# Gate row of an AdaLN block moved behind the first key product, with the second query two scores later and the gate weights loaded earlier

## Chip, cores and metric

The kernel runs on all 8 cores of one Trainium2 chip. Each core takes 128 of the 1024 tokens; no data passes between the cores. The metric is the device time in microseconds of the slowest core.

## What is computed

A transformer block with adaptive layer norm and a mixture of experts. From a condition vector `c` a matrix `wmod` gives six rows per batch: shift, scale and gate for the attention (`sa`, `ca`, `ga`) and for the experts (`sb`, `cb`, `gb`).

```python
mod = (_silu(L0_c) @ L0_wmod).reshape(L0_c.shape[0], 6, 1, -1)
sa, ca, ga, sb, cb, gb = (mod[:, 0], mod[:, 1], mod[:, 2], mod[:, 3], mod[:, 4], mod[:, 5])
ga = (2 * (ga >= 0) - 1) * jnp.maximum(jnp.abs(ga), 0.25)
gb = (2 * (gb >= 0) - 1) * jnp.maximum(jnp.abs(gb), 0.25)
h = _layernorm(x, axis=-1) * (1 + ca) + sa
x = x + ga * _L0_attn_ref(h, L0_attn_Wqkv, L0_attn_Wout)
h = _layernorm(x, axis=-1) * (1 + cb) + sb
x = x + gb * _L0_ffn_ref(h, ...)
```

The input is 2 x 512 tokens of width 256. The attention has 16 heads of 128. The experts are 64 with 96 hidden units each; every token takes the 8 with the largest router logits. All is float32.

## The kernel before

A core holds its 128 own tokens and, as keys, the 512 tokens of its batch. Heads go in four groups (`HG`) of four (`GH`). Keys and values are never formed: the query of a group is multiplied by its key weights ("key product", `query_key`, line 1015), giving `qk`, and the scores are `qk` times the normalised tokens; the probabilities mix the tokens (`mixing`), and the value and output weights come after that. Most products that decide accuracy run as three passes over a high and a low half (`three_pass`, line 961): ScalarE writes the high half of an operand from PSUM, VectorE the low half as the difference.

All order is written out by hand, one instruction stream for each engine, with semaphores between them. TensorE's stream around the change is lines 1156 to 1184: the first query, transposes of the tokens, `query_key(0)`, `query(1)`, `scores(0, 0..2)`, `query_key(1)`, `scores(0, 3)`, then two matmuls that give the first gate row (`gate_row_part`, line 986, into PSUM bank 6), then for each head of group 0 a transposition of its probabilities (`transpose_probs`, line 1046) and the scores of the same head of group 1, then `query(2)` and `mixing(0)`. In the profile a float32 matmul has two records.

What these steps wait for: `query(1)` for its weights `wqk` (semaphore `wq_loaded`) and for ScalarE's copy of the first query, as both queries use bank 6. `query_key(g)` for `q_copy(g)`, which writes `q_t`. `scores(0, 0)` for the low half of the keys and, before each half of `qk`, for that half of `qk_lo` (line 729). `transpose_probs(0, j)` for the normalised probabilities of GpSimd (line 402), and for j = 0, 1 also for the two halves of `qk_lo(1)`, whose banks it takes over; for j = 2, 3 for `pt_lo` of head j - 2 (line 746). `scores(1, j)` for the exponents of head j of group 0. `query(2)` waits for the copy of the gate row out of bank 6.

```python
if g < HG - 1 and j < 2:

    pe.wait_ge(qk_lo_done, DC * (g + 1) + j + 1)
elif g < HG - 1:

    pe.wait_ge(pt_lo_done, g * GH + j - 1)
```

ScalarE's stream there: `qk_high(0)`, `q_copy(1)`, the high half of the tokens, three exponents, `qk_high(1)`, the fourth exponent, then `pt_high` and the exponents of group 1 in turn. VectorE's: the low halves of the keys, `qk_low(0)`, the maxima with the inverses of the row sums, `qk_low(1)` ahead of the fourth maximum, the copy of the gate row (`copy_gate`, line 770), then `pt_low` of each head with the maxima of group 1; in the first two turns of this the gate is clamped in four steps (lines 774 to 788). GpSimd multiplies the output weights by the clamped gate (`scale_output`, line 409) and later takes their low half (`output_low`, line 417), for which `output` on TensorE waits.

Loads are issued by SyncE on one queue, in the order of lines 363 to 393: tokens and shift weights, first query weights in two halves, first key weights, second query and key weights (`load_wqk(1)`), the gate weights (256 KB), the router, the first value and output weights, and so on. An issue can wait for an event of TensorE: `load_wqk(2)` waits for the first query and first key product, `load_wqk(3)` for the second ones.

Of the kernel before, what the change touches and what calls it, by code (L numbers as in the profile page):

```python
# [51 lines left out]
def build_program():  # L52
# [17 lines left out]
    with ctx:  # L70
# [128 lines left out]
        gate_b_bank = bank[3]  # L199
        v_half_bank = (bank[6], bank[0])  # L200
        gate_bank, up_bank, ht_bank, down_bank, logit_bank = bank[0:2], bank[2:4], bank[4:6], bank[6], bank[7]
        shift_bank, scale_bank, gate_a_bank = wide_bank[1], (head_bank, bank[3]), head_bank
        tail_bank = (logit_bank, gate_bank[0])


# [87 lines left out]
        @block.sync  # L293
        def _(sp):
            def load_wq(g):
                if g >= 2:

                    sp.wait_ge(q_ready, g - 1)
                sp.dma_start(wqk[g % 2][:, 0, :], wqk_in[g, 0]).then_inc(wq_loaded[g % 2], 16)

            def load_wq_half(c):
                half = slice(c * GH * P, (c + 1) * GH * P)
                sp.dma_start(wqk[0][:, 0, half], wqk_in[0, 0, :, half]).then_inc((wq_half_loaded, wq_loaded[0])[c], 16)

            def load_wk(g):
                if g >= 2:

                    sp.wait_ge(qk_ready, DC * (g - 1))
                sp.dma_start(wqk[g % 2][:, 1, :], wqk_in[g, 1]).then_inc(wk_loaded[g % 2], 16)

            def load_wqk(g):
                load_wq(g)
                load_wk(g)

            def load_wvo(g):
                if g >= 2:

                    sp.wait_ge(v_ready, g - 1)
                    sp.wait_ge(wo_lo_done, g - 1)
                sp.dma_start(wvo[g % 2][:].rearrange("p a b -> p (a b)"), wvo_in[g]).then_inc(wvo_loaded[g % 2], 16)  # L320

            def load_gate_up(n):
                place = n % PLACES
                if n >= PLACES:

                    sp.wait_ge(gate_ready, place + 1)
                    sp.wait_ge(up_ready, place + 1)
                elif n >= 9:

                    sp.wait_ge(o_done, HG)  # L330
                elif n >= 7:

                    sp.wait_ge(s_ready, HEADS)
                elif n >= EARLY:

                    sp.wait_ge(qk_ready, DC * HG)
                sp.dma_start(gu[place][:].rearrange("p a b -> p (a b)"),
                             experts_in[n, :, 0:GU_PARTS * PART]).then_inc(gu_loaded[place], 16)

            def load_down(n):  # L340
                place = n % PLACES
                if n >= PLACES:

                    sp.wait_ge(down_done, place + 1)
                elif n >= 8:

                    sp.wait_ge(o_done, HG)
                elif n >= 7:

                    sp.wait_ge(s_ready, HEADS)  # L350
                elif n >= EARLY:

                    sp.wait_ge(qk_ready, DC * HG)
                sp.dma_start(down[place][:], experts_in[n, :, DOWN * PART:PARTS * PART]).then_inc(down_loaded[place], 16)

            def load_experts(n):
                load_gate_up(n)
                load_down(n)

            def load_wmod(dst, first, last, loaded):  # L360
                sp.dma_start(dst.rearrange("p m c d -> p m (c d)"), wmod_in[first:last + 1].rearrange("m p n -> p m n")).then_inc(loaded, 16)

            sp.dma_start(x_own[:], x_in[:, 0:DIM]).then_inc(x_own_loaded, 16)
            load_wmod(wmod_shift_a[:], SHIFT_A, SHIFT_A, wmod_shift_loaded)
            sp.dma_start(x_rest[:, 0:KT - 2, :].rearrange("p t d -> p (t d)"),
                         x_in[:, DIM:(KT - 1) * DIM]).then_inc(x_mid_loaded, 16)
            sp.dma_start(x_rest[:, KT - 2, :], x_in[:, (KT - 1) * DIM:KT * DIM]).then_inc(x_last_loaded, 16)
            for c in range(DC):
                load_wq_half(c)
            load_wk(0)  # L370
            load_wqk(1)
            sp.dma_start(wmod_gate_a[:].rearrange("p c d -> p (c d)"), wmod_in[GATE_A]).then_inc(wmod_gate_loaded, 16)
            sp.dma_start(router_w[:].rearrange("p c e -> p (c e)"), router_in).then_inc(router_loaded, 16)
            load_wvo(0)
            load_wqk(2)
            load_wvo(1)
            load_experts(0)
            load_experts(1)
            load_wqk(3)
            for n in range(2, EARLY):  # L380
                load_experts(n)
            load_wvo(2)
            load_wvo(3)
            for n in range(EARLY, 7):
                load_experts(n)

            sp.wait_ge(pt_ready, GH * (HG - 1))
            load_wmod(wmod_b[:], SHIFT_B, GATE_B, wmod_b_loaded)
            load_experts(7)
            load_gate_up(8)  # L390
            load_down(8)
            for n in range(9, EG):
                load_experts(n)
            for half in range(DC):
                cols = slice(half * P, (half + 1) * P)
                sp.wait_ge(y_done, half + 1)
                sp.dma_start(y_out[:, cols], y[:, cols]).then_inc(stored, 16)
            sp.wait_ge(stored, 32)
# [96 lines left out]
        def _(act):  # L495
            def q_copy(g):
                act.wait_ge(q_ready, g + 1)
                if g > 0:

                    act.wait_ge(qk_ready, DC * g)  # L500
                nc.scalar.activation(q_t[:], head_bank[:], ACT.Copy, scale=SCALE).then_inc(q_copied, 1)
# [10 lines left out]
            def exponent(g, j):  # L512
                col = g * GH + j
                act.wait_ge(max_done, col + 1)
                if g >= 2:

                    act.wait_ge(pt_ready, (g - 2) * GH + j + 1)
                nc.scalar.activation(probs[g % 2][:, j, :], score_bank(j)[:], ACT.Exp, bias=neg_max[:, col:col + 1],  # L518
                                     accum_out=row_sum[:, col:col + 1]).then_inc(exp_done, 1)
# [81 lines left out]


            qk_high(0)
            q_copy(1)
            act.wait_ge(xn_done, KT)
            nc.scalar.activation(xn_hi[:], xn[:], ACT.Copy).then_inc(xn_hi_done, 1)
            for j in range(3):
                exponent(0, j)
            qk_high(1)
            exponent(0, 3)  # L610
            for g in range(HG):
# [88 lines left out]
        def _(dve):  # L700
# [35 lines left out]
            def maximum(g, j):  # L736
                col = g * GH + j
                dve.wait_ge(s_ready, col + 1)
                nc.vector.tensor_reduce(neg_max[:, col:col + 1], score_bank(j)[:], AX_X, ALU.max, negate=True).then_inc(max_done, 1)  # L739
# [74 lines left out]


            qk_low(0)
            maximum(0, 0)
            maximum(0, 1)
            invert(0, 0)
# [3 lines left out]
            maximum(0, 3)  # L823
            invert(0, 2)
            invert(0, 3)
            copy_gate(0, gate_a_bank[:, 0:DIM])
            for g in range(HG):
                for j in range(GH):
                    pt_low(g, j)
# [130 lines left out]
        def _(pe):  # L960
# [28 lines left out]
            def query(g):  # L989
                pe.wait_ge(wq_loaded[g % 2], 16 * (g // 2 + 1))  # L990
                if g < 3:

                    pe.wait_ge(q_copied, g)
                else:

                    pe.wait_ge(o_lo_done, g - 2)
                if g == 2:
                    pe.wait_ge(rows_copied, 1)
                for j in range(GH):
                    for c in range(DC):  # L1000
                        last = nc.tensor.matmul(head_bank[:, j * P:(j + 1) * P], wq_of(g, c, j), h_own[:, c, :],  # L1001
                                                start=(c == 0), stop=(c == DC - 1))
                last.then_inc(q_ready, 1)
# [157 lines left out]
                    if t == KT - 1:  # L1161
                        last.then_inc(xt_ready, 1)
            query_key(0)
            query(1)
            for j in range(3):
                scores(0, j)
            query_key(1)
            scores(0, 3)
            pe.wait_ge(wmod_gate_loaded, 16)
            for c in range(DC):  # L1170
                last = gate_row_part(gate_a_bank, wmod_gate_a[:], c)
            last.then_inc(rows_ready, 1)
            for g in range(HG - 2):
                for j in range(GH):
                    transpose_probs(g, j)
                    scores(g + 1, j)
                query(g + 2)
                mixing(g)

                if g > 0:  # L1180
                    output(g - 1, LATE_HEADS, o_hi_done, o_lo_done, g)
                value(g)
                query_key(g + 2)
                output(g, EARLY_HEADS, o_hi_done, o_lo_done, g + 1)
# [155 lines left out]
```

## Time and profile before

| what | us |
|---|---|
| three timed runs | 156.57, 158.11, 175.96 |
| their median | 158.11 |
| the profiled execution | 156.46 |
| its span (slowest core, first to last instruction) | 154.9 |
| spans of its eight cores | 153.7 to 154.9 |
| granted TensorE clock, all cores | 1.000 |

The profile is of one execution and shows the slowest core, core 4; the trace has all eight. Times in the timeline count from the start of the core's span. The numbers of the prediction are in this execution's time.

### The profile page before, as it was taken

How to read it: one execution, taken by the hardware profiler on the slowest of the kernel's cores; microseconds unless marked ns; L12 is line 12 of the kernel's file. 1: busy time of each engine (PE TensorE's matmuls, PEld its weight loads, DVE VectorE, ACT ScalarE, POOL GpSimd, SP SyncE). 2: the span in 40 equal slices, each digit the busy share in tenths (PEclk: the TensorE clock that was granted, in tenths of full speed). 3: DMA queues.
4: the chain of work that ended last, by engine and by line, in shares of the span. 5: the costliest groups of instructions: out<-in, count | busy, mean ns of one | idle time of the engine just before them, and what ended most of it. 6: DMA issues, size and time to landing. Idle time of an engine off the chain costs nothing.

```text
span 154.9 us, 3293 instructions; the slowest of 8 cores (153.7 to 154.9 us)
## 1 busy us (share of the span) xinstructions
PE 149.3 (96%) x951; PEld 135.3 (87%) x951; DVE 103.3 (67%) x228; ACT 98.8 (64%) x175; POOL 69.6 (45%) x54
## 2 busy tenths in 40 slices
PE   6898899999999999999999999999999999999994
PEld 3586888888898889988898898999999999999993
DVE  0356255892057711567249947499999999999963
ACT  3537355669475696756778255896888987746320
POOL 2120093489999599999999300095000000000040
PEclk9999999999999999999999999999999999999999
DMA  5798999999996000399997003999999500000001
GB/s 47 220 308 283 341 318 337 320 325 344 331 339 271 4 6 0 89 352 311 242 319 281 3 2 89 279 305 325 330 336 342 244 4 0 0 0 4 0 2 34
DMA packets 8337, 29.77 MB, mean 192 GB/s; under 512 B 1024, under 2 KB 1664, under 8 KB 7808
## 3 DMA queue, kind: packets, MB, share of 16 engines
q1 hardware_dynamic: 8032, 29.30, 59.2%
q10 hardware_dynamic: 288, 0.26, 0.5%
q8 instruction: 8, 0.13, 0.3%
q14 instruction: 9, 0.07, 0.2%
HBM read 29.43 MB, written 0.13 MB: 191 GB/s over the span
## 4 chain that ended last, share of the span: by engine, by line
PE 88%; DMA 7%; SPq 2%; issue 1%; DVE 0%; DVEq 0%
PE bank L1232 7%; PE bank L1233 7%; PE bank L1241 7%; DMA wqk<-wqk 7%; PE bank L965 5%; PE bank L963 5%; PE bank L964 5%; PE bank L1075 5%; PE bank L1074 5%; PE bank L1081 5%; PE bank L1055 5%; PE bank L1097 4%; PE bank L1001 4%; PE bank L1027 3%; PE bank L1260 3%; PE bank L1261 3%
## 5 line engine op out<-in xcount | busy, mean ns | idle before, releaser
L721 DVE TENSOR_TENSOR gu_lo<-gu,we_hi 128x768 fp32r<-128x768 f32 x24 | 26.2, 1096 | 0.0
L563 ACT ACTIVATE we_hi<-gu 128x768 fp32r<-128x768 f32 x32 | 25.3, 845 | 0.0
L1232 PE MATMUL bank<-we_hi,h_hi 128*128 128x384 f32 x64 | 22.8, 356 | 0.0
L1233 PE MATMUL bank<-gu_lo,h_hi 128*128 128x384 f32 x64 | 21.6, 338 | 0.0
L492 POOL TENSOR_TENSOR down<-down,gates 128x768 f32<-128x768 f32 x1 | 1.8, 1835 | 41.3 <-DVE down_lo L726 41.3
L406 POOL TENSOR_TENSOR probs<-probs,row_inv 128x512 f32<-128x512 f32 x16 | 16.3, 1046 | 4.7 <-DVE row_inv L744 4.7
L1241 PE MATMUL bank<-we_hi,h_lo 128*128 128x384 f32 x64 | 16.4, 338 | 0.0
L906 DVE SCALAR_TENSOR_TENSOR hidden<-bank,routing,silu_g 128x96 f32<-128x96 f32 x64 | 15.6, 301 | 1.0 <-ACT silu_g L682 1.0
L518 ACT ACTIVATE probs<-bank,neg_max 128x512 f32<-128x512 f32 x16 | 11.0, 687 | 8.2 <-DVE neg_max L739 8.2
L748 DVE TENSOR_TENSOR pt_lo<-bank,pt_hi 128x512 fp32r<-128x512 f32 x16 | 10.7, 687 | 7.3 <-ACT pt_hi L526 7.2
L675 ACT ACTIVATE ht_hi<-bank 128x384 fp32r<-128x384 f32 x15 | 7.4, 493 | 12.8 <-PE bank L1252 12.7
L428 POOL TENSOR_TENSOR gu_lo<-gu,we_hi 128x768 fp32r<-128x768 f32 x8 | 14.6, 1849 | 0.0
L739 DVE TENSOR_REDUCE neg_max<-bank 128x1 f32<-128x512 f32 x16 | 11.0, 688 | 4.2 <-PE bank L965 4.2
L963 PE MATMUL bank<-keys_hi,qk_hi 128*128 128x512 f32 x32 | 13.8, 430 | 0.0
L1074 PE MATMUL bank<-pt_hi,xn_hi 128*128 128x512 f32 x32 | 12.7, 398 | 0.0
L965 PE MATMUL bank<-keys_hi,qk_lo 128*128 128x512 f32 x32 | 12.6, 394 | 0.0
L570 ACT ACTIVATE down_hi<-down 128x768 fp32r<-128x768 f32 x15 | 12.6, 845 | 0.0
L964 PE MATMUL bank<-keys_lo,qk_hi 128*128 128x512 f32 x32 | 12.5, 392 | 0.0
L1075 PE MATMUL bank<-pt_hi,xn_lo 128*128 128x512 f32 x32 | 12.5, 391 | 0.0
L526 ACT ACTIVATE pt_hi<-bank 128x512 fp32r<-128x512 f32 x16 | 9.2, 598 | 5.1 <-PE bank L1055 5.1
L1232 PEld LDWEIGHTS bank<-we_hi,h_hi 128*128 128x128 f32 x64 | 12.0, 188 | 0.4 <-issue 0.3
L1233 PEld LDWEIGHTS bank<-gu_lo,h_hi 128*128 128x128 f32 x64 | 12.1, 189 | 0.0
(147 smaller groups left out, 362.6 us busy)
## 6 DMA issues: line engine op xcount, KB each, us to landing
gu<-experts SPq DMA_DIRECT2D x16, 768.0 KB, 14.1
down<-experts SPq DMA_DIRECT2D x16, 384.0 KB, 14.7
wvo<-wvo SPq DMA_DIRECT2D x4, 1024.0 KB, 10.1
wqk<-wqk SPq DMA_DIRECT2D x7, 512.0 KB, 11.0
wmod_b<-wmod SPq DMA_DIRECT2D x1, 768.0 KB, 9.9
wqk<-wqk SPq DMA_DIRECT2D x2, 256.0 KB, 6.9
wmod_scale_a<-wmod ACTq DMA_DIRECT2D x1, 256.0 KB, 5.5
wmod_shift_a<-wmod SPq DMA_DIRECT2D x1, 256.0 KB, 5.3
```

Of the source, the lines that this page charges most:

```text
L406: nc.gpsimd.tensor_tensor(probs[g % 2][:, j, :], probs[g % 2][:, j, :], row_inv[:, col:col + 1].broadcast_to([P, SEQ]), ALU.mult).then_inc ...
L563: nc.scalar.activation(we_hi[n % EARLY][:, part, :], gu[n % PLACES][:, part, :], ACT.Copy).then_inc(we_hi_done[part], 1)
L721: nc.vector.tensor_tensor(gu_lo[n % PLACES][:, part, :], gu[n % PLACES][:, part, :], we_hi[n % EARLY][:, part, :].bitcast(F32), ALU.subtra ...
L906: nc.vector.scalar_tensor_tensor(out=hidden[n % 2][:, part], in0=up_bank[n % 2][:, part], scalar=routing[:, ex:ex + 1], in1=silu_g[n % 2][ ...
L963: nc.tensor.matmul(dst, hi, moving_hi, start=start, stop=False)
L964: nc.tensor.matmul(dst, hi, moving_lo, start=False, stop=False)
L965: return nc.tensor.matmul(dst, lo, moving_hi, start=False, stop=stop)
L1074: nc.tensor.matmul(wide_bank[c][:], xn_hi[:, k, d], hi, start=(k == 0), stop=False)
L1075: nc.tensor.matmul(wide_bank[c][:], xn_lo[:, k, d], hi, start=False, stop=False)
L1232: nc.tensor.matmul(bank_cols, h2_hi[:, c, :], we_hi[n % EARLY][:, part, cols], start=(c == 0), stop=False)
L1233: nc.tensor.matmul(bank_cols, h2_hi[:, c, :], gu_lo[n % PLACES][:, part, cols], start=False, stop=False)
L1241: last = nc.tensor.matmul(bank_cols, h2_lo[:, c, :], we_hi[n % EARLY][:, part, cols], start=False, stop=(c == DC - 1))
```

## The change

The gate row's product moves from behind `scores(0, 3)` to directly behind `query_key(0)`, and goes to bank 3 in place of bank 6. `query(1)` moves from there to behind `scores(0, 1)`. The wait for the copied gate row moves from `query(2)` to ahead of `scores(0, 3)`, which writes bank 3. ScalarE's `q_copy(1)` moves behind two exponents. VectorE copies the gate row right behind `qk_low(0)`; the clamp stays where it was. The gate weights are issued before `load_wqk(1)` in place of behind it.

```diff
-        shift_bank, scale_bank, gate_a_bank = wide_bank[1], (head_bank, bank[3]), head_bank
+        shift_bank, scale_bank, gate_a_bank = wide_bank[1], (head_bank, bank[3]), bank[3]
...
             load_wk(0)
+            sp.dma_start(wmod_gate_a[:].rearrange("p c d -> p (c d)"), wmod_in[GATE_A]).then_inc(wmod_gate_loaded, 16)
             load_wqk(1)
-            sp.dma_start(wmod_gate_a[:].rearrange("p c d -> p (c d)"), wmod_in[GATE_A]).then_inc(wmod_gate_loaded, 16)
...
             qk_high(0)
-            q_copy(1)
             act.wait_ge(xn_done, KT)
             nc.scalar.activation(xn_hi[:], xn[:], ACT.Copy).then_inc(xn_hi_done, 1)
-            for j in range(3):
-                exponent(0, j)
+            exponent(0, 0)
+            exponent(0, 1)
+            q_copy(1)
+            exponent(0, 2)
             qk_high(1)
...
             qk_low(0)
+            copy_gate(0, gate_a_bank[:, 0:DIM])
             maximum(0, 0)
...
             invert(0, 3)
-            copy_gate(0, gate_a_bank[:, 0:DIM])
...
-                if g == 2:
-                    pe.wait_ge(rows_copied, 1)
...
             query_key(0)
-            query(1)
-            for j in range(3):
-                scores(0, j)
-            query_key(1)
-            scores(0, 3)
             pe.wait_ge(wmod_gate_loaded, 16)
             for c in range(DC):
                 last = gate_row_part(gate_a_bank, wmod_gate_a[:], c)
             last.then_inc(rows_ready, 1)
+            scores(0, 0)
+            scores(0, 1)
+            query(1)
+            scores(0, 2)
+            query_key(1)
+            pe.wait_ge(rows_copied, 1)
+            scores(0, 3)
```

## Rows read from the trace of the kernel before

**Rows 1.** Page: span, and the chain that ended last by engine
```profile
span 154.9 us, 3293 instructions; the slowest of 8 cores (153.7 to 154.9 us)
...
PE 88%; DMA 7%; SPq 2%; issue 1%; DVE 0%; DVEq 0%
```

**Rows 2.** Cores: span in us, granted TensorE clock
```profile
core 0: 153.7 us, clock 1.000
...
core 4: 154.9 us, clock 1.000
...
core 7: 154.5 us, clock 1.000
```

**Rows 3.** Core 4: products and the chain's transfer; last, core 5
```profile
12.88 2.00 PE L1027 MATMUL bank<-q_t,wqk 128*128 128x128 f32 x16
...
15.88 2.02 PE L1001 MATMUL bank<-h_own,wqk 128*128 128x128 f32 x16 [1.00 <-DMA wqk<-wqk]
...
21.86 1.95 PE L1027 MATMUL bank<-q_t,wqk 128*128 128x128 f32 x16
...
4.65 10.99 DMA wqk<-wqk
...
14.96 2.02 PE L1001 MATMUL bank<-h_own,wqk 128*128 128x128 f32 x16 [0.84 <-DMA wqk<-wqk]
```

**Rows 4.** TensorE, timeline of core 0: start us, us, engine, line
```profile
12.91 2.02 PE L1027 MATMUL bank<-q_t,wqk 128*128 128x128 f32 x16 [0.18 <-ACT q_t L501]
14.77 1.95 PE L1001 MATMUL bank<-h_own,wqk 128*128 128x128 f32 x16
16.47 0.48 PE L963 MATMUL bank<-keys_hi,qk_hi 128*128 128x512 f32 x1
16.79 0.39 PE L964 MATMUL bank<-keys_lo,qk_hi 128*128 128x512 f32 x1
...
17.25 0.40 PE L963 MATMUL bank<-keys_hi,qk_hi 128*128 128x512 f32 x1
...
20.67 1.95 PE L1027 MATMUL bank<-q_t,wqk 128*128 128x128 f32 x16
...
23.84 1.03 PE L987 MATMUL bank<-wmod_gate_a,silu_c 128*128 128x256 f32 x4
24.70 0.60 PE L1055 MATMUL bank<-ident,probs 128*128 128x128 f32 x4
...
28.36 0.60 PE L1055 MATMUL bank<-ident,probs 128*128 128x128 f32 x4
```

**Rows 5.** Transfers in windows: cores 0, 7 (second query) and 4 (gate)
```profile
wqk<-wqk SPq DMA_DIRECT2D x1, 512.0 KB, 9.2
...
wqk<-wqk SPq DMA_DIRECT2D x1, 512.0 KB, 9.7
...
wmod_gate_a<-wmod SPq DMA_DIRECT2D x1, 256.0 KB, 11.7
```

**Rows 6.** ScalarE and VectorE in the timeline of core 0
```profile
12.16 0.60 ACT L501 ACTIVATE q_t<-bank 128x512 f32<-128x512 f32 x1 [1.63 <-PE bank L1011]
...
14.92 0.75 DVE L732 SCALAR_TENSOR_TENSOR qk_lo<-bank,cols_a,qk_hi 128x512 fp32r<-128x512 f32 x1 [0.23 <-ACT qk_hi L509]
...
15.82 0.75 DVE L732 SCALAR_TENSOR_TENSOR qk_lo<-bank,cols_a,qk_hi 128x512 fp32r<-128x512 f32 x1
...
23.18 0.75 DVE L732 SCALAR_TENSOR_TENSOR qk_lo<-bank,cols_a,qk_hi 128x512 fp32r<-128x512 f32 x1 [1.48 <-ACT qk_hi L509]
...
26.27 0.59 ACT L526 ACTIVATE pt_hi<-bank 128x512 fp32r<-128x512 f32 x1
...
26.96 0.69 DVE L748 TENSOR_TENSOR pt_lo<-bank,pt_hi 128x512 fp32r<-128x512 f32 x1
...
28.70 0.68 DVE L748 TENSOR_TENSOR pt_lo<-bank,pt_hi 128x512 fp32r<-128x512 f32 x1
```

**Rows 7.** GpSimd in the timeline of core 0
```profile
39.13 4.68 POOL L422 TENSOR_TENSOR wo_lo<-wvo,wo_hi 128x1024 fp32r<-128x1024 f32 x2
```

## The prediction

> **What bounds the kernel now.** I read the page first. The span is 154.9 us; the chain that ended last is 88% TensorE and 7% transfers [rows 1], and the page names one transfer there, wqk<-wqk. So what counts is TensorE's order of work, and each gap in it. Around the span lie 156.46 - 154.9 = 1.56 us, which I keep.
>
> Next the cores. Core 4 sets the end with 154.9 us, core 7 has 154.5, and the other six lie from core 0's 153.7 up to 154.3 [rows 2]. The reader should note how flat this is: a change that helps one core shows only down to the next.
>
> Then TensorE's records of core 4 beside core 0. On core 4 the second query (line 1001) starts 1.00 us late, released by the transfer of its weights [rows 3]. On core 0 it starts at 14.77, right behind the first key product (12.91), with no wait [rows 4]. The landings agree: the second query's weights were issued at 4.65 and took 10.99 us on core 4, so they landed at 15.64 [rows 3]; on core 0 they landed 9.2 us after an issue at 4.34, at 13.5, and on core 7 at 4.32 + 9.7 = 14.0 [rows 5]. Only cores 4 and 5 have this wait, 1.00 and 0.84 us [rows 3]; a transfer's row gives the microseconds from issue to landing, the issue times are SyncE's in the timeline. Measured from the start of the first key product, the rest of the span is 153.7 - 12.91 = 140.8 us on core 0 and 154.9 - 12.88 = 142.0 on core 4: the wait accounts for nearly all of the difference. So before any edit: two cores have this gap, and it is worth 1.2 us at most.
>
> **The change part by part.** I work it on core 0, which has no wait, and carry it over.
>
> *Gate row moved forward.* Its four matmuls (two products) stand from 23.84 to 24.70, 0.86 us [rows 4]. It leaves that place and costs the same 0.86 us behind the first key product. By itself this is zero.
>
> *The first scores now come before their operands.* Before, the second query covered 16.47 - 14.77 = 1.70 us. Now only the gate row's 0.86 stands there: TensorE is free for scores(0,0) at 14.77 + 0.86 = 15.63. They need qk_lo, whose first half VectorE writes from 14.92 to 15.67 and the second from 15.82 to 16.57 [rows 6]. From VectorE's end to TensorE's start about 0.15 us pass (ScalarE's q_t copy ends at 12.16 + 0.60 = 12.76, the key product starts at 12.91 [rows 4, 6]). So the first half starts at 15.82 (0.19 late); its three matmuls take 17.25 - 16.47 = 0.78, so the second half would start at 16.60 and gets its operand at 16.72 (0.12 late). Sum 0.31 us of new idle. Bounds: 0.0 if the handover were free and the gate row ran long, 0.5 if both handovers are longer; I take 0.31. The keys' low half is done at 14.70 in VectorE's timeline and does not count.
>
> *Query placed two scores later.* The query costs the same 1.70 us, but the run of scores is now cut once more. The first score matmul after a query is followed 0.32 us later by the next (16.47 to 16.79 [rows 4]), others 0.23: add 0.10. Its wait for weights goes: it now starts at 16.72 + 0.70 + 1.36 = 18.78, while the latest landing, core 4's 15.64, is delayed by the 256 KB of gate weights ahead of it to some 16.5 (the first key weights had landed there at 12.3, so 512 KB took 3.3 us at worst; half of that on top of 15.64 gives 17.3 as the upper end). Both lie before 18.78, so the 1.00 and 0.84 us vanish on cores 4 and 5.
>
> Second key product: after scores(0,2), as before. It needs q_t: the query ends at 20.48, the copy takes 0.60 and before ended 17.47 - 14.77 = 2.70 after the query's start, so 21.48, and the key product starts at 20.48 + 1.46 = 21.94. Hidden with 0.4 to spare. Ahead of the copy on ScalarE now stand two exponents; each follows its maximum by 0.1, and the second maximum ends 0.27 + 0.69 us after scores(0,1), at 19.74, its exponent at 20.5: also done. In sum the second key product moves from 20.67 to 20.67 + 0.86 + 0.31 + 0.10 = 21.94, by 1.27.
>
> *Where the gate row stood there is now no cover.* From the second key product on, ScalarE and VectorE keep their distances: the exponent of score 2, then qk_hi, then qk_lo, whose first half ends at 23.18 + 0.75 = 23.93, 3.26 after the key product's start [rows 6]. scores(0,3) end 23.84 - 20.67 = 3.17 after it; before, the gate row held the first transpose to 4.03. Now the transpose is late by its wait for qk_lo: 3.26 + 0.15 = 3.41. So 0.62 of the 0.86 are got back at once. The third transpose waits for the first pt_lo, which ends at 26.96 + 0.69 = 27.65 [rows 6], 6.98 after the key product's start; with 0.15 that is 7.13, against 3.41 + 2 x 1.83 = 7.07: 0.06 more. The fourth, by the same reading (28.70 + 0.68, 8.71 + 0.15 = 8.86), finds TensorE at 8.95: free. What is left of the gain is 28.36 - 20.67 - 7.13 = 0.56.
>
> *VectorE's gate copy* (0.42 at 26.57) moves to just behind qk_lo, where VectorE is idle until its first maximum. The wait for it ahead of scores(0,3) is long over. At the old place pt_lo started at 26.96, 0.1 after its pt_hi (26.27 + 0.59 = 26.86 [rows 6]), so the copy was not what held it: nothing gained, and at most 0.05. The gate's clamp stays in place, and with it GpSimd's scaling. GpSimd's first low half of the output weights ends at 39.13 + 2.34 = 41.47, TensorE asks for it at 43.12 [rows 7]: 1.65 us spare, of which 0.56 are used. Beyond this I find no later anchor: each later load and product is released by TensorE's own progress.
>
> *Loads.* Gate weights between first key and second query weights: 256 KB and one issue of 0.48 us. On SyncE the issue of query weights 3 waits for the second query, now 20.5 instead of 16.7; that load landed at 35 us and is used at the fourth query, past 51 us. Nothing. The gate weights landed at 5.93 + 11.7 = 17.6 on core 4 [rows 5]; in their new place they come between 12.3 and 15.7, I take the middle, 14.0, against a need at 14.74. On core 7 between 12.2 and 14.0, against 15.40. So no wait, thin on core 4.
>
> On core 4 the loads landed in the order of issue, at 15.64 [rows 3] and 17.6 [rows 5]. The Trainium skill (DMA: Bandwidth & Descriptors, Queues, rings and completion order) says each DMA engine takes descriptors in ring order, but that a copy spread over several engines completes when the last of them does, so that completion is not first-in-first-out per issuing engine. By that rule the gate weights may come later than the middle; this is rival 2.
>
> **Sum.** Without the wait: 1.27 - 0.56 = +0.71 us. Core 4: the key product stood 21.86 - 12.88 = 8.98 after the first one and will stand 9.03 after it; 0.05 - 0.56 = -0.51, span 154.4. Core 5 likewise about 153.6. Core 7: 154.5 + 0.7 = 155.2, the new slowest; cores 1 and 6 155.0. Slowest against slowest: 155.2 - 154.9 = +0.3 us, so 155.2 + 1.56 = 156.8. The shown median is 158.11; one of its three readings, 175.96, is far off, 156.57 is next to the profiled 156.46. My number is on the scale of these two. About 2% (3 us) is what can be told from no change.
>
> **Rivals.**
> 1. *The late weights decide, so it gets faster.* If in most executions some core is held up and is the slowest, the slowest gains 0.5, and up to 0.9 if the new waits are smaller than I read: 156.46 - 0.6 = 155.9. For: core 4 is the slowest here. Against: its lead is only 0.4 over core 7, which has no wait.
> 2. *Slower: gate weights arrive late.* TensorE works in order, so scores and all behind them stand still. If they land where the second query's weights did (15.7 on core 4) the row starts 1.0 late: core 4 gets 155.4, 0.2 over the forecast. It decides from 0.8 us late on core 4 (154.4 + 0.8 = 155.2), and at once on core 7; at a landing halfway to the next load (core 4's next is 17.0, so 16.3, 1.6 late) the end is 156.0 and the time 157.6.
> 3. *VectorE becomes the bound.* From pt_lo on it has no idle time to speak of (its records start at 26.96, 27.57, 27.89, 28.09 and 28.70, each when the one before ends; first and last of the five in [rows 6]); if the transposes stick to it on each of four turns, the 0.56 is lost: 155.7, time 157.3. Against: the fourth transpose has 0.1 to spare by the reading above.
> 4. *The query still waits on its weights*, that is, the change does not do what it says: they would have to land 3 us later than now. Time about 157.
>
> **How the numbers follow.** Forecast 60%, rival 1 17%, rival 2 12%, rival 3 8%, rival 4 3%. All lie within 1.2 us of 156.46. The range goes down to 155.6 (rival 1 with the smaller waits), and up to 158.4: the third shown reading 158.11, an ordinary execution as far as I see, plus 0.3. No case reaches 3 us either way; I leave 3% for faster and 4% for slower for readings that scatter, 93% for within.
>
> **What would show it.** Right: no DMA wait ahead of line 1001 on any core; scores(0,0) waiting on qk_lo for 0.2, then 0.1; first key product to second about 9.0 us on every core; first transpose 3.4 behind the second key product, third 7.1; the cores' spans less their key product's start all alike, 141.5. Wrong: a DMA ahead of line 987; 8.6 or less between the key products (handovers hidden); a second key product that waits on q_t; transposes further apart than 1.83.

## The result and the profile after

The changed kernel is slower by a little: its time stands to that of before at 1.0038 (95% interval 1.0021 to 1.0055), which on 156.4 us is 0.6 us (0.3 to 0.9). The medians of 20 runs are 156.90 after and 156.43 before; the three runs shown with the profile had a median of 158.11, so two of those three were no typical ones. The difference is well under the 2% that the prediction took as the least that can be told. Executions that ran clearly longer, with some cores at a lower granted clock, are left out of all ratios and spans; in the runs e5 to e8 below, two or all four of cores 0 to 3 ran at 0.86 in every execution, of before too, so no times are given for these runs, and they are read on cores 4 to 7, which ran at 1.00.

The page of the profile after, span and chain by engine:

```profile
span 155.2 us, 3293 instructions; the slowest of 8 cores (153.3 to 155.2 us)
...
PE 91%; DMA 5%; SPq 1%; issue 1%; DVE 0%; DVEq 0%
```

Against [rows 1] the transfers' share has fallen from 7% to 5% and TensorE's has risen from 88% to 91%, and the span is longer. The chain loses less to transfers, and more on TensorE has come in its place. Core 0's TensorE in the timeline shows it (start, duration, engine, line; line numbers are off by one against before):

```profile
13.67 2.02 PE L1026 MATMUL bank<-q_t,wqk 128*128 128x128 f32 x16
...
15.53 1.03 PE L988 MATMUL bank<-wmod_gate_a,silu_c 128*128 128x256 f32 x4
16.59 0.47 PE L964 MATMUL bank<-keys_hi,qk_hi 128*128 128x512 f32 x1
...
17.48 0.47 PE L964 MATMUL bank<-keys_hi,qk_hi 128*128 128x512 f32 x1
...
18.24 0.40 PE L964 MATMUL bank<-keys_hi,qk_hi 128*128 128x512 f32 x1
...
19.62 1.95 PE L1000 MATMUL bank<-h_own,wqk 128*128 128x128 f32 x16
...
22.78 1.95 PE L1026 MATMUL bank<-q_t,wqk 128*128 128x128 f32 x16
...
26.19 0.63 PE L1054 MATMUL bank<-ident,probs 128*128 128x128 f32 x4
...
29.91 0.63 PE L1054 MATMUL bank<-ident,probs 128*128 128x128 f32 x4
...
33.60 1.95 PE L1000 MATMUL bank<-h_own,wqk 128*128 128x128 f32 x16
```

Read it against [rows 4]. First key product to second: 22.78 - 13.67 = 9.11 us, before 7.76. Second key product to first transpose: 26.19 - 22.78 = 3.41, before 4.03. To the third: 7.13, before 7.69. There is no wait on line 1000 here or on any other core. VectorE in the same timeline, which ends the two waits:

```profile
15.69 0.75 DVE L733 SCALAR_TENSOR_TENSOR qk_lo<-bank,cols_a,qk_hi 128x512 fp32r<-128x512 f32 x1
...
25.30 1.41 DVE L733 SCALAR_TENSOR_TENSOR qk_lo<-bank,cols_a,qk_hi 128x512 fp32r<-128x512 f32 x2 [1.49 <-ACT qk_hi L509]
29.07 0.69 DVE L749 TENSOR_TENSOR pt_lo<-bank,pt_hi 128x512 fp32r<-128x512 f32 x1 [0.33 <-ACT pt_hi L526]
```

The first half of qk_lo ends at 15.69 + 0.75 = 16.44 and the first scores start 0.15 later, at 16.59; TensorE was through with the gate row at 15.53 + 0.86 = 16.39. pt_lo ends at 29.76 and the third transpose starts at 29.91, again 0.15 later. So the two handovers of the forecast are there. The cores of the profile after (span, granted clock), and core 1's first key product:

```profile
core 0: 155.2 us, clock 1.000
core 1: 153.3 us, clock 1.000
...
11.68 2.02 PE L1026 MATMUL bank<-q_t,wqk 128*128 128x128 f32 x16 [0.17 <-ACT q_t L501]
```

Core 0's first key product starts at 13.67, core 1's at 11.68. From there to the end core 0 needs 141.5 us and core 1 141.6; all eight lie within 141.5 to 141.8. Before, cores without the transfer's wait needed 140.8 to 141.0. That is the whole effect on one core: on average 0.77 us more without a wait, about 0.4 less with one of 1.0 (142.0 before). What is left between the cores is where they start.

### The profile page after: what moved, and what is told of

Its sections match the earlier page's. It is cut to its first block, busy times and chain, and to the rows that moved or that the text cites. A ratio compares the mean times of both kernels' runs of the same rounds, so it can differ in the third digit from the quotient of the medians.

```text
span 155.2 us, 3293 instructions; the slowest of 8 cores (153.3 to 155.2 us)
## 1 busy us (share of the span) xinstructions
PE 150.5 (97%) x951; PEld 135.3 (87%) x951; DVE 103.3 (67%) x228; ACT 98.6 (64%) x175; POOL 69.7 (45%) x54
## 4 chain that ended last, share of the span: by engine, by line
PE 91%; DMA 5%; SPq 1%; issue 1%; DVE 0%; DVEq 0%
PE bank L1233 7%; PE bank L1234 7%; PE bank L1242 7%; PE bank L964 5%; DMA wqk<-wqk 5%; PE bank L966 5%; PE bank L965 5%; PE bank L1073 5%; PE bank L1074 5%; PE bank L1054 5%; PE bank L1026 5%; PE bank L1080 5%; PE bank L1096 4%; PE bank L1000 3%; PE bank L1261 3%; PE bank L1262 3%
## 5 line engine op out<-in xcount | busy, mean ns | idle before, releaser
L749 DVE TENSOR_TENSOR pt_lo<-bank,pt_hi 128x512 fp32r<-128x512 f32 x16 | 10.7, 687 | 7.6 <-ACT pt_hi L526 7.5
L676 ACT ACTIVATE ht_hi<-bank 128x384 fp32r<-128x384 f32 x15 | 7.4, 492 | 12.8 <-PE bank L1253 12.7
L964 PE MATMUL bank<-keys_hi,qk_hi 128*128 128x512 f32 x32 | 13.9, 435 | 0.0
## 6 DMA issues: line engine op xcount, KB each, us to landing
wqk<-wqk SPq DMA_DIRECT2D x7, 512.0 KB, 10.5
```

The lines of the kernel that those rows point to most:

```text
L964: nc.tensor.matmul(dst, hi, moving_hi, start=start, stop=False)
```

## The experiments

All eight cores of each profile were read in the same way. The columns: K0-K1 from first to second key product, K1-T0 and K1-T2 from the second one to the first and third transpose, K0-Q2 from the first key product to the third query, each in us on cores without a transfer's wait; then the ratio to before in the job of the run. A job is a set of kernels that were timed together, before among them; e1 to e4 are one, e5 to e8 one, e9 to e12 one. Times of different jobs are less comparable: the mean span of cores 4 to 7 of before was 154.12, 153.85 and 154.14 in the three.

```
kernel                        K0-K1  K1-T0  K1-T2  K0-Q2  ratio (95%)
before                        7.76   4.03   7.69   19.10
the change                    9.11   3.41   7.13   19.93  1.0038 (1.0021 to 1.0055)
e1  before again              7.76   4.03   7.68   19.10  0.9991 (0.9966 to 1.0015)
e2  load order alone          7.75   4.03   7.68   19.09  1.0067 (1.0048 to 1.0087)
e3  gate row alone            8.61   3.41   7.13   19.43  1.0025 (1.0003 to 1.0046)
e4  query alone               9.11   4.03   7.69   20.45  1.0076 (1.0056 to 1.0097)
e9  change + exponent later   9.12   3.16   6.82   19.60  1.0054 (1.0024 to 1.0084)
e10 gate row + exponent later 8.63   3.16   6.82   19.12  1.0016 (0.9993 to 1.0039)
e11 query's weights in halves 7.75   4.03   7.69   19.09  0.9998 (0.9968 to 1.0027)
e12 e10 and e11 together      8.64   3.16   6.83   19.13  0.9995 (0.9964 to 1.0026)
```

From the rows of the change, e1 and e3, the change's 0.83 us up to the third query (19.93 - 19.10) splits in two: 0.33 come with the gate row alone (e3), and the other 0.50 with the second query's later place on top of it.

**e1, before again.** No edit.

> The kernel before, unchanged. Theory A (the slowest core mostly has no or a short wait for the second query's weights): over the executions the slowest core's span is mostly 154.2 to 154.7, below the 154.9 of the profiled execution that the forecast started from, so that adding 0.7 us to a core without the wait gives the measured +0.6. Theory B (the wait for the weights sets the end as a rule): the slowest core's span is 154.9 or more in most executions. In the profile a core without that wait spends 140.8 us from its first key product to its end.

The slowest core's span was at the median 154.8 over nine executions of this run and 154.7 over 22 of before in the same job. Of the 31, 17 lie within theory A's 154.2 to 154.7, and 14 at 154.8 or more. So 154.9 was a little high, but not rare, and this run does not decide between the theories. The profile has waits on three cores, 0.4 to 1.2 us of K0-K1. Core 2, the slowest (154.7), has one; core 6 has none, starts late and ends close behind (154.4):

```profile
13.19 2.01 PE L1027 MATMUL bank<-q_t,wqk 128*128 128x128 f32 x16
15.70 1.46 PE L1001 MATMUL bank<-h_own,wqk 128*128 128x128 f32 x11 [0.51 <-DMA wqk<-wqk]
...
13.67 2.02 PE L1027 MATMUL bank<-q_t,wqk 128*128 128x128 f32 x16 [0.18 <-ACT q_t L501]
15.53 1.73 PE L1001 MATMUL bank<-h_own,wqk 128*128 128x128 f32 x14
```

**e2, load order alone.**

```diff
             load_wk(0)
+            sp.dma_start(wmod_gate_a...)
             load_wqk(1)
-            sp.dma_start(wmod_gate_a...)
```

> Only the gate weights' load is moved ahead of the second query's. Theory A: the second query's weights land 0.6 to 1.2 us later and the wait ahead of the second query appears on most cores, 0.3 to 1.0 us, and the time rises by 0.3 to 0.8 us. Rival C (the load order costs nothing): no core waits that did not before, time the same within 0.2 us. First key product to second: 7.8 us without wait, up to 8.8 with it.

1.0067, 1.05 us slower: more than expected. The mean over all cores' spans rose by 0.5 us (154.08 to 154.59) and the slowest by 1.05. Waits stand on three cores and not on most, but core 4's is 1.60 us:

```profile
16.88 2.02 PE L1001 MATMUL bank<-h_own,wqk 128*128 128x128 f32 x16 [1.60 <-DMA wqk<-wqk]
```

That core's K0-K1 is 9.59, and it sets the end (155.8). Rival C is out: the load order alone costs about as much as the whole change or more (the two intervals overlap), and needs the query's later place or the gate row in front of it as a cover.

**e3, gate row alone.** As the change, but on TensorE

```diff
             last.then_inc(rows_ready, 1)
+            query(1)
             scores(0, 0)
             scores(0, 1)
-            query(1)
             scores(0, 2)
```

and ScalarE's q_copy(1) back ahead of the tokens' high half.

> Gate row, its copy and its load as in the change, second query left ahead of all scores. Theory A: no idle time ahead of the first scores, 8.6 us between the key products on every core, 3.41 from the second key product to the first transpose (a wait for qk_lo stays), third transpose at 7.1; from first key product to third query 19.4 us against 19.1 before and 19.9 with the change; time about 0.3 us above before at most, 0.4 below the change. Rival D (moving the gate row itself costs the 0.7): as slow as the change.

The stages came as expected to 0.03 us: 8.61, 3.41, 7.13, 19.43; one core of eight waited 0.21 us for the query's weights. The time is 0.4 us above before; it reads 0.2 below the change, but the intervals (1.0003 to 1.0046 and 1.0021 to 1.0055) do not tell them apart. With the gate row and the query both ahead of them the first scores do not wait. So moving the gate row costs 0.33 us, all of it behind the second key product, where the row had been the cover: rival D falls for the stages.

**e4, query alone.** Before, with the query behind scores(0,1) and ScalarE's order to match.

> Second query behind two scores, gate row and loads as before. Theory A: the first scores wait for qk_lo for 1.05 us and again 0.1, the key products lie 9.1 us apart, the first transpose stays 4.03 behind the second key product, and a core needs about 1.3 us more than before: time 1.1 to 1.3 us above before, 0.5 above the change. Rival D (the query's place is free, the gate row's costs): no slower than before.

The first scores stand 2.91 us behind the first key product, with nothing between:

```profile
15.64 0.47 PE L964 MATMUL bank<-keys_hi,qk_hi 128*128 128x512 f32 x1 [0.89 <-DVE qk_lo L733]
...
16.53 0.47 PE L964 MATMUL bank<-keys_hi,qk_hi 128*128 128x512 f32 x1
```

K0-Q2 is 20.45, 1.35 more than before, and the time 1.2 us above before. 9.11 between the key products is the same as with the change: whether the gate row fills the gap ahead of the scores or not, they start when qk_lo is there. The gate row in that place is thus free, and the query's late place is what lengthens the stretch.

**e5, the change with the old load order.**

> The change with the gate weights' load left behind the second query's and key's. Theory A: TensorE stands ahead of the gate row until the weights land at 16 to 17.6 us, 1 to 3 us late, and everything behind it moves by that: the key products lie 10.5 to 12 us apart, time 1.5 to 2.5 us above the change. Rival E (the load's place does not matter, the gate row is short): the key products stay 9.1 apart.

Cores 4 to 7 all waited for the gate weights, 1.2 to 1.8 us, for instance core 4:

```profile
16.91 1.10 PE L988 MATMUL bank<-wmod_gate_a,silu_c 128*128 128x256 f32 x4 [1.84 <-DMA wmod_gate_a<-wmod]
```

K0-K1 was 10.1 to 10.7, at and below the lower end of what was expected: with the row this late the scores' 0.3 us of waiting for qk_lo is gone. The four cores needed 142.6 to 143.3 us from their first key product, 1.0 to 1.6 more than with the change. This is rival 2 of the prediction with its price. The mean span of these four cores over the run's three executions is 1.9 us above that of before over eleven in the same job.

**e6 and e9, the change with one exponent later.** qk_high(1) waits in ScalarE's order behind the exponent of score 2; here it goes first.

```diff
             q_copy(1)
+            qk_high(1)
             exponent(0, 2)
-            qk_high(1)
             exponent(0, 3)
```

> The change, with ScalarE's exponent of score 2 behind qk_high(1) in place of ahead of it. Theory A (the transpose waits for qk_lo, and qk_lo for that exponent): the first transpose comes 3.17 behind the second key product in place of 3.41, the third at 6.85 in place of 7.13, a core needs 0.3 us less than with the change, time 0.2 to 0.35 less. Rival F (VectorE's pt_lo sets the third transpose whatever comes first): first transpose 3.17, third still 7.13, time as the change.

> The kernel of the exponent behind qk_high(1) again, for its time. Theory A, from the stages already seen (19.60 from first key product to third query against 19.93 with the change and 19.10 before without wait): mean span of a core 154.25, time 156.5 to 156.6, between before and the change. Rival F: as the change, 156.8 to 156.9.

In e6 core 4 has the key product at 22.11, the first transpose at 25.28 (3.17) and the third at 28.95 (6.84):

```profile
22.11 1.95 PE L1026 MATMUL bank<-q_t,wqk 128*128 128x128 f32 x16
25.28 0.60 PE L1054 MATMUL bank<-ident,probs 128*128 128x128 f32 x4
...
28.95 0.60 PE L1054 MATMUL bank<-ident,probs 128*128 128x128 f32 x4
```

Rival F falls: pt_lo came earlier along with the rest. A core needs 0.33 us less than with the change (19.60; 141.2 to 141.4 to its end). The time of e9 does not show it: 1.0054, where theory A had 156.5 to 156.6 and the median was 156.87, and a mean span of 154.68, where it had 154.25. In e9 one core also waited 0.34 us for the gate weights, the thin place of the forecast:

```profile
15.54 1.10 PE L988 MATMUL bank<-wmod_gate_a,silu_c 128*128 128x256 f32 x4 [0.34 <-DMA wmod_gate_a<-wmod]
```

**e7 and e10, gate row alone, with the exponent later.**

> Gate row moved, query left in place, and the exponent of score 2 behind qk_high(1). Theory A: no idle time is left in the stretch: 8.61 between the key products, first transpose at 3.17, 19.1 from first key product to third query, the same as before without the transfer's wait, and that wait is mostly gone: mean span of a core 153.8 to 153.9 against 154.08 before, time 0.1 to 0.4 us below before. Rival F: 19.4, time as with the gate row alone.

> Gate row alone moved, exponent behind qk_high(1), again for its time. Theory A: 19.1 on cores without a wait and few waits: mean span of a core 153.8 to 153.95, time 0.1 to 0.3 us below before. Rival: the waits that remain (the gate weights push the query's back) keep the slowest core where it was, time as before.

19.10 to 19.12 on cores without a wait: not a tenth of idle time is left against before. The waits did not all go away: core 6 waited in both profiles (K0-K1 8.96 in e7 and 9.38 in e10, there with 0.51 us put down to the query's weights), probably since the gate weights ahead push these back by about as much as the gate row covers. Mean span 154.20, before in the same job 154.15; the time is that of before. So theory A has the stages right and the time wrong (it had 153.8 to 153.95), and the rival of e10's expectation has the time.

**e8 and e11, the query's weights in halves.** Before, with the second query run as the first one is.

```diff
+            for c in range(DC):
+                load_wq1_half(c)
-            load_wqk(1)
+            load_wk(1)
...
-            query(1)
+            second_query()
```

> The kernel before with the second query's weights loaded in two halves and the query run over the first half for all heads, then the second (as the first query is). Nothing else moves. Theory A (what before loses is only the wait for these weights, up to 1.0 us on about three cores of ten): first half is needed when before needed the whole, second 0.85 us later; the wait falls by up to 0.85 us where it was, 7.76 between the key products on nearly every core, mean span of a core 153.8 to 153.9, slowest 0.2 to 0.4 us below before. Rival G (the halves land no earlier than the whole, since a transfer is spread over all engines): waits stay, time as before.

> The second query's weights in halves, again for its time. Theory A: mean span of a core 153.8 to 153.9, the slowest of eight 0.1 to 0.4 us below before. Rival G: as before.

The waits went as theory A has it: none on cores 4 to 7 of e8, and on one core of e11, 0.2 us of K0-K1; before had five on the 16 cores of two profiles. That speaks against rival G, though when the halves landed against the whole was not compared. The time did not follow: 0.9998, mean span 154.12 against 154.15.

**e12, all three.**

> All three together: gate row first, query's weights in halves, exponent behind qk_high(1). Theory A: no wait for weights on any core, 19.1 from first key product to third query on all, mean span of a core 153.75 to 153.85, time 0.2 to 0.4 us below before. Rival H (the start ahead of the first key product, which scatters by over 1 us between cores, sets the slowest): no lower than with the halves alone.

K0-K1 is 8.62 to 8.64 and K0-Q2 19.10 to 19.14 on all eight cores, so no wait for the second query's weights is left, and every core needs 140.7 to 140.8 us from its first key product. The ratio is 0.9995, with 0.9964 to 1.0026 around it: no gain that could be told, and no more than with the halves alone. What sets the end instead can be read on core 1 of the profile, one of the run's longer executions (157.29 us):

```profile
12.93 1.13 PE L1017 MATMUL bank<-h_own,wqk 128*128 128x128 f32 x8 [1.43 <-DMA wqk<-wqk]
14.90 2.02 PE L1043 MATMUL bank<-q_t,wqk 128*128 128x128 f32 x16 [0.18 <-ACT q_t L508]
```

```profile
core 0: 153.3 us, clock 1.000
core 1: 155.7 us, clock 1.000
```

It waited 1.43 us for the first query's weights, started its first key product at 14.90 and so ended at 155.7, while core 0 ended at 153.3. That is rival H. Of the ten profiles outside e5 to e8, seven (after, e3, e4, e9 to e12) have as the slowest core the one whose first key product starts last (13.67 to 14.90 us), and on six of these seven that core had waited for the first query's weights (0.21 to 1.43 us). In the other three (before, e1, e2) the slowest core is one that waited for the second query's weights. So both kinds of wait can set the end, and where the second is taken away the first still does.

## Why the prediction was right or wrong

**Where it was wrong: what the forecast was set against.** The 156.8 us lie close to the 156.90 measured. What failed is the comparison. The median that stood beside the forecast was 158.11, and the prediction took it for "an ordinary execution as far as I see"; against it 156.8 reads as 1.3 us faster. The median of before over 20 runs is 156.43, and the change makes the kernel 0.6 us slower.

The step of the sum that failed with it is "Slowest against slowest: 155.2 - 154.9 = +0.3". It added 0.71 us to a core without the wait and gave 0.4 of that back, because core 4 of one execution, with its wait of 1.00 us, was the bar. Two things speak against this credit. Over many executions the slowest core of before lies a little lower: 154.7 in the middle of 22, 154.85 in the middle of 30 in another job, against 155.2 over 14 of the changed kernel. And taking the wait away brings nothing back: in e11 it is nearly gone with nothing else moved, and the mean span over all cores changes by -0.03 us, in e12 by -0.06. Without the credit the sum would have been +0.7, which also lies within the measured 0.3 to 0.9. How much of the 0.3 us between the forecast and the measured middle is this credit stays open, since +0.3 lies at the very edge of that interval.

That the span of 155.2 was met to the tenth is partly luck. The forecast had it on core 7, from that core's start at 13.54. In the profile after core 7 ended at 154.2, and core 0 at 155.2 because its first key product started at 13.67; the sum has no term for where a core starts.

**First key product to second.** Forecast 9.03 on every core, measured 9.08 to 9.14. The terms: gate row 0.86, and the scores 1.06 us behind the gate row's start as forecast (15.82 - 14.77 = 1.05). The second half of qk came 0.89 after the first, forecast 16.72 - 15.82 = 0.90. The 0.08 too little is the restart behind it: the run of the next score began at 18.24 in the same timeline, 0.76 us after 17.48, and the sum had 0.70. A wait inside a run of scores costs its own length and another 0.06 to 0.1.

**The lost cover.** Forecast 3.41 and 7.13, measured 3.41 and 7.13. The fourth transpose was forecast free at 8.95 and came at 8.99. e3 shows the late first transpose (3.41) without the query's move, and e9, where it comes 0.25 us earlier (3.16), that this wait hangs on one exponent in ScalarE's order.

**The waits gone.** Right: none on line 1000 on any core. What that is worth was wrong, as said.

**VectorE's copy, GpSimd, SyncE's order.** Counted at nothing. The sums of the stages leave no room for a cost there: 19.93 - 19.10 = 0.83 up to the third query, and to the end 0.77. The 0.06 less was not looked into.

**Gate weights.** Forecast at 14.0 on core 4 against a need at 14.74, and landed there at 12.7 (core 0: 4.63 + 8.8 = 13.4, ahead of the second query's weights at 5.41 + 10.5 = 15.9). The middle was too late a guess for the profile, and e9's one wait of 0.34 shows that the other end occurs. Rival 2's mechanism is real and costs 1.0 to 1.6 us where it strikes on all cores (e5).

**Rivals.** 1 (faster, the waits decide) fell by the time. Its premise is half true: in both profiles of before a core with the wait is the slowest, but another without it ends only 0.3 to 0.4 us earlier. 3 (pt_lo holds each transpose) fell with K1-T2 at 7.13 and the fourth at 8.99. 4 fell, as no core waits on line 1000.

## What to carry to other kernels

Where eight cores run the same program and the slowest counts, a wait that strikes two or three cores in one profile is worth at most the difference between the slowest core with it and the slowest without it, over many executions, and not its own length; here nothing could be measured of it (e11). What is added to every core was paid in full, as far as the intervals tell. And a sum is set against the median of many executions: of the three first shown, one was ordinary. Work that is taken out of a place was often the cover for a short chain of other engines: look up what the next instruction waits for and when that lands, as here for qk_lo at two places (0.3 and 0.24 us). And work moved into a gap is free only while the gap is there: the gate row was (e4 against the change), the query's new place was not.

## What the runs showed that was not expected

The start of the first key product scatters more than all else: 11.7 to 14.9 us over the profiled cores of these kernels, while from there to the end cores without a wait agree to about 0.3 us in each kernel. All twelve starts later than 13.9 us stand behind waits for the first loads (shift weights, first query or first key weights), 0.57 to 2.11 us in sum.

Taking away the second query's wait altogether (e11, e12) left the mean span of a core where it was (154.12 and 154.09 against 154.15), though by the two profiles of before, where the waits cost 0.3 us per core on average, as much should have come free. The spread of 0.6 us between cores does not hide it: by the scatter between executions the standard errors of these means are 0.03 to 0.07 us. The other kernels say the same. In one job with before, the mean span moved as if before had no such wait:

| run | a core needs more than before without a wait | mean span against before, same job |
|---|---|---|
| e3 | 0.3 | 0.44 |
| e4 | 1.3 | 1.30 |
| e9 | 0.4 | 0.53 |
| e10 | 0.0 | 0.06 |
| e6, cores 4 to 7 | 0.4 | 0.37 |
| e7, cores 4 to 7 | 0.0 | -0.04 |
| e8, cores 4 to 7 | 0.0 | -0.03 |

Two readings are left. Either the executions of before wait less than its two profiles do, or these kernels start later: in the profiles of e2 to e4 and e9 to e12 the first key product starts at 13.2 to 13.7 us on the average of eight cores, in the two of before at 13.1 and 12.9. One profile per kernel is too little to decide, and the profile after (12.7) does not fit the second reading, so this stays open.
